# The state's product of a Mamba2 chunk in two parts and three passes, and a new division of the projection jobs

**Profile.** The page is one execution under the profiler, slowest core; times in us unless marked ns, Lnnn a source line. Parts: engine busy times, 40 slices in busy tenths (PEclk is TensorE's granted clock), DMA queues, the critical chain, the costliest instruction groups (busy, mean ns, idle before and its releaser), DMA issues. The chain is left out here.

```text
span 1787.5 us, 27028 instructions
## 1 busy us (share of the span) xinstructions
PE 1736.0 (97%) x10204; PEld 1396.3 (78%) x10204; DVE 1371.6 (77%) x1648; ACT 1134.2 (63%) x1490; POOL 891.3 (50%) x643
## 2 busy tenths in 40 slices
PE   8889999999999999999999999999999999899998
PEld 7668888887878788777888787878887888677587
DVE  4688887888888888788888888888888888664173
ACT  4766757676676677675767667666767675652040
POOL 3345555455555655455645555565545555444050
PEclk9999999999999999999999999999999999999999
DMA  5653535353534534444635354453434353533040
GB/s 164 184 151 105 177 107 175 101 163 97 160 113 118 169 116 148 130 146 130 199 107 163 100 158 113 121 166 116 148 113 148 105 179 106 160 99 115 6 115 24
DMA packets 167345, 233.00 MB, mean 130 GB/s; under 512 B 26320, under 2 KB 98640, under 8 KB 167216
## 3 DMA queue, kind: packets, MB, share of 16 engines
q1 hardware_dynamic: 167216, 231.28, 42.8%
HBM read 224.94 MB, written 6.29 MB: 129 GB/s over the span
## 5 line engine op out<-in xcount | busy, mean ns | idle before, releaser
L1160 PE MATMUL ring<-hid,w 128*128 128x512 f32 (+1 forms) x3984 | 964.3, 396 | 10.4 <-DVE hid L1067 2.9
L1160 PEld LDWEIGHTS ring<-hid,w 128*128 128x128 f32 (+1 forms) x3984 | 738.6, 188 | 182.9 <-issue 27.9
L532 POOL TENSOR_TENSOR w<-w_room,w 128x512 fp32r<-128x512 f32 (+1 forms) x332 | 427.2, 1294 | 459.0 <-ACT w L639 457.6
L826 DVE SCALAR_TENSOR_TENSOR cacc<-ring,cpar,cacc 128x511 f32<-128x511 f32 (+2 forms) x480 | 358.8, 748 | 221.5 <-ACT cacc L649 209.1
L649 ACT ACTIVATE cacc<-ring,cpar 128x512 f32<-128x512 f32 x160 | 123.8, 774 | 216.7 <-PE ring L1160 213.1
L639 ACT ACTIVATE w<-w_room 128x512 fp32r<-128x512 f32 (+1 forms) x332 | 204.6, 619 | 18.1 <-DMA w_room<-ffn_up 10.6
L717 ACT ACTIVATE E<-E 128x1024 f32<-128x1024 f32 x128 | 135.1, 1056 | 101.5 <-DVE E L909 100.9
L657 ACT ACTIVATE xc<-cacc 128x512 f32<-128x512 f32 x160 | 100.9, 631 | 117.3 <-DVE cacc L826 117.2
L909 DVE TENSOR_TENSOR E<-E,pM 128x1024 f32<-128x1024 f32 x128 | 155.2, 1213 | 5.3 <-DMA E<-cs_rows 3.6
L568 POOL TENSOR_TENSOR yhl<-y,yhl 128x1024 fp32r<-128x1024 f32 x64 | 153.7, 2401 | 0.0
L917 DVE TENSOR_TENSOR E<-E,pM 128x1024 f32<-128x1024 f32 x128 | 149.9, 1212 | 0.0
(11 more groups left out here) (125 smaller groups left out, 2118.2 us busy)
## 6 DMA issues: line engine op xcount, KB each, us to landing
w_room<-w_pieces SPq DMA_DIRECT2D x288, 256.0 KB, 3.0
E<-cs_rows SPq DMA_DIRECT2D x128, 512.0 KB, 4.8
wo_room<-w_out SPq DMA_DIRECT2D x64, 512.0 KB, 5.5
ecsb<-ecs_rows SPq DMA_DIRECT2D x96, 256.0 KB, 4.4
w_room<-ffn_gate SPq DMA_DIRECT2D x20, 256.0 KB, 3.5
w_room<-ffn_up SPq DMA_DIRECT2D x20, 256.0 KB, 3.2
acc<-hid_rows SPq DMA_DIRECT2D x8, 256.0 KB, 4.1
stat_rows<-wo_room SPq DMA_DIRECT2D x1, 2048.0 KB, 8.1
```

Source lines behind the costliest of these rows:

```text
L532: pool.tensor_tensor(w[:, k, 1, :, 0:r], w_room[:, k, 1, :, 0:r], w[:, k, 0, :, 0:r].bitcast(F32), ALU.subtract).then_inc(w_lo, 1)
L826: dve.scalar_tensor_tensor(out=o, in0=bank(job)[:, 0:S - d], scalar=cpar[:, u % 2, t, TAPS - 1 - d:TAPS - d], in1=o, op0=ALU.mult, op1=ALU ...
L1160: mm = pe.matmul(bank(job)[0:r, :], w[:, wslot(job), x, k, 0:r], hid[:, v, k, :], start=(i == 0), stop=(i == len(passes) - 1))
```

**Old kernel.**

| | before |
|---|---|
| time, median of 3 runs | 1787.95 us |
| profiled execution, own time | 1789.35 us |
| its span | 1787.5 us |
| TensorE (PE) busy | 1736.0 us, 97% |
| VectorE (DVE) busy | 1371.6 us, 77% |
| ScalarE (ACT) busy | 1134.2 us, 63% |
| GpSimd (POOL) busy | 891.3 us, 50% |
| mean granted TensorE clock | 0.994 |

**Task.**

```python
proj = hidden_states @ in_proj_w.T                      # gate, x|B|C, dt
xBC = silu(causal_conv4(xBC_t) + conv_b)
xdt = xc * dtc[..., None]
scores = einsum('bclhn,bcshn->bchls', Cc, Bc) * Lmat
Ydiag = einsum('bchls,bcshp->bclhp', scores, xdt)
decay_states = exp(cs[..., -1:] - cs)
states = einsum('bclhn,bchl,bclhp->bchpn', Bc, decay_states, xdt)   # per chunk
new = carry * chunk_decay + st                                      # over the chunks
Yoff = einsum('bclhn,bchpn,bchl->bclhp', Cc, prev, exp(cs))
yg = (Ydiag + Yoff + x * D) * silu(gate)
out = yg * rsqrt(mean(yg ** 2) + EPS) * norm_w @ out_proj_w.T
```

**Modification.** The state's product of steps q = 0 and q = 2 gets two parts (B transposed: bT_parts; decayed x: xds_hi and xds_lo, which share room with y and xds) and three fp32r passes, and moves behind project_out on TensorE and behind add_out on VectorE. The rounding is a copy on ScalarE, the rest a subtraction on GpSimd. The step q = 1 keeps the fp32 product; VectorE there takes the exponents and two pieces of scale_wo ahead of the state. The sum of squares moves into project_out, behind its first pass. The jobs of a unit are divided otherwise among the steps.

```diff
+        def in_parts(n):
+            return n % CPB in (0, 2)
...
-                c = [[0, 1, 2], [3], [4, 5, 6], [7, 8, 9]][q]
-                g = [[0, 1], [2, 3, 4], [5, 6], [7]][q]
+                kinds = [[("c", 0), ("c", 1), ("g", 0), ("c", 2), ("g", 1)],
+                         [("g", 2), ("g", 3), ("g", 4), ("g", 5)],
+                         [("c", 3), ("g", 6), ("c", 4), ("c", 5)],
+                         [("c", 6), ("c", 7), ("c", 8), ("c", 9), ("g", 7)]][q]
...
-                if q == 1:
-                    kinds = [("c", c[0]), ("g", g[0]), ("g", g[1]), ("g", g[2])]
-                elif q == CPB - 1:
-                    kinds = [("c", c[0]), ("g", g[0]), ("c", c[1]), ("c", c[2])]
-                else:
-                    kinds = [("c", c[0]), ("g", g[0]), ("c", c[1]), ("g", g[1]), ("c", c[2])]
...
+            def decayed_x_rest(n):                       # GpSimd, between the splits of j[1] and j[2]
+                pool.wait_ge(xh_done, kX(n) + 1)
+                pool.tensor_tensor(xds_lo[:, :, :], xds[:, :, :], xds_hi[:, :, :].bitcast(F32), ALU.subtract
+                                   ).then_inc(xl_done, 1)
...
+            def decayed_x_rounded(n):                    # ScalarE, between evacuate(j[1]) and evacuate(j[2])
+                act.wait_ge(xds_done, kS(n) + 1)
+                if n:
+                    act.wait_ge(y_lo, n)
+                    act.wait_ge(sq_done, n)
+                act.activation(xds_hi[:, :, :], xds[:, :, :], ACT.Copy).then_inc(xh_done, 1)
...
+                if in_parts(n):                          # VectorE, b_and_c
+                    dve.tensor_copy(bT_parts[:, 0, :], bt_ps).then_inc(bt_hi, 1)
+                    dve.wait_ge(bt_hi, kX(n) + 1)
+                    dve.tensor_tensor(bT_parts[:, 1, :], bt_ps, bT_parts[:, 0, :].bitcast(F32), ALU.subtract
+                                      ).then_inc(bt_out, 1)
...
-                if q < CPB - 1:                          # VectorE, the step
+                if q == 1:
+                    exponents(n + 1, 1)
+                    scale_wo(u, 0, 2)
+                if q == 1:
                     state(n)
-                if n + 1 < NS:
+                    scale_wo(u, 2, XT)
+                elif n + 1 < NS:
                     exponents(n + 1, 1)
-                if q == 1:
-                    scale_wo(u, 0, XT)
                 if n:
                     mean_square(n - 1)
                 scores(n)
                 if n:
                     add_out(n - 1)
+                if in_parts(n):
+                    state(n)
...
                 for t in range(XT):                      # TensorE, project_out
                     pe.matmul(bank(job)[:, :], yhl[:, 0, t, :], wo[:, 0, t, :], start=(t == 0), stop=False)
+                square_sum(n)
...
+            def state_in_parts(n):
+                pe.wait_ge(xh_done, kX(n) + 1)
+                pe.wait_ge(bt_out, kS(n) + 1)
+                pe.wait_ge(xl_done, kX(n) + 1)
...
+                for h in range(2):
+                    for x, v in ((xds_hi, 0), (xds_hi, 1), (xds_lo, 0)):
+                        mm = pe.matmul(pA[:, h * 512:(h + 1) * 512], bT_parts[:, v, :],
+                                       x[:, h * HALF:(h + 1) * HALF, :].rearrange("p a b -> p (a b)"),
+                                       start=(x is xds_hi and v == 0), stop=(x is xds_lo))
+                mm.then_inc(st_mm, 1)
...
-                if q < CPB - 1:                          # TensorE, the step
+                if q == 1:
...
                 if late(n):
                     run(j[3])
                 if n:
-                    square_sum(n - 1)
                     project_out(n - 1)
+                if in_parts(n):
+                    state_in_parts(n)
```

More of the change, by code:

```diff
@@ L76, in build @@
         xdt = sb("xdt", [P, HG, HD])
-        xds = sb("xds", [P, HG, HD])
+        xds_lo, xds = sb_shared(("xds_lo", [P, HG, HD], F32R), ("xds", [P, HG, HD], F32))
         xD = sb("xD", [P, XT, P])
-        y = sb("y", [P, XT, P])
+        xds_hi, y = sb_shared(("xds_hi", [P, HG, HD], F32R), ("y", [P, XT, P], F32))
         prev = sb("prev", [P, HG, HD])
@@ L87, in build @@
         triu = sb("triu", [P, P])
-        bT = sb("bT", [P, P])
+        bT_parts, bT_pair = sb_shared(("bT_parts", [P, 2, P], F32R), ("bT_pair", [P, 2, P], F32))
         red = sb("red", [P, P])
@@ L101, in build @@
         cb_ps, bt_ps, cbm, cs_ps = pM[:, 0:P], pM[:, P:2 * P], pM[:, 2 * P:3 * P], pM[:, 3 * P:3 * P + CPB * HG]
+        bT = bT_pair[:, 0, :]
         wo_raw = wo_room[:, 1, :, :]
@@ L175, in build @@
         xds_done = sem("xds_done")
+        xh_done = sem("xh_done")
+        xl_done = sem("xl_done")
         xd_done = sem("xd_done")
@@ L178, in build @@
         cb_out = sem("cb_out")
+        bt_hi = sem("bt_hi")
         bt_out = sem("bt_out")
@@ L233, in kD, with kX @@
             return 2 * (n // CPB) + min(max(n % CPB - 1, 0), 2)
+        def in_parts(n):
+            return n % CPB in (0, 2)
+        def kX(n):
+            return 2 * (n // CPB) + (n % CPB + 1) // 2
         def heads(col):
@@ L259, in jobs_of @@
             if u + 1 < U:
-                c = [[0, 1, 2], [3], [4, 5, 6], [7, 8, 9]][q]
-                g = [[0, 1], [2, 3, 4], [5, 6], [7]][q]
+                kinds = [[("c", 0), ("c", 1), ("g", 0), ("c", 2), ("g", 1)],
+                         [("g", 2), ("g", 3), ("g", 4), ("g", 5)],
+                         [("c", 3), ("g", 6), ("c", 4), ("c", 5)],
+                         [("c", 6), ("c", 7), ("c", 8), ("c", 9), ("g", 7)]][q]
                 if n == 0:
                     return [[("c", 1, 0)], [], [("c", 1, 1)], [], [("c", 1, 2)]]
-                if q == 1:
-                    kinds = [("c", c[0]), ("g", g[0]), ("g", g[1]), ("g", g[2])]
-                elif q == CPB - 1:
-                    kinds = [("c", c[0]), ("g", g[0]), ("c", c[1]), ("c", c[2])]
-                else:
-                    kinds = [("c", c[0]), ("g", g[0]), ("c", c[1]), ("g", g[1]), ("c", c[2])]
                 parts = [[(k, u + 1, t)] for k, t in kinds]
+                if n == CPB * (G - 1) - 1:
+                    return parts[:3] + [parts[3] + parts[4], []]
                 return parts + [[]] * (5 - len(parts))
@@ L418, in _ @@
             sp.dma_start(triu[:, :], tri).then_inc(const_in, 16)
-            sp.dma_start(bT[:, :], last_row).then_inc(const_in, 16)
+            sp.dma_start(bT, last_row).then_inc(const_in, 16)
             sp.dma_start(ident[:, :], identity).then_inc(const_in, 16)
@@ L603, in _ @@
                     y_rest(n - 1)
-                for job in j[1] + j[2]:
+                for job in j[1]:
+                    split_after(job)
+                if in_parts(n):
+                    decayed_x_rest(n)
+                for job in j[2]:
                     split_after(job)
@@ L772, in _ @@
                 evacuate(j[1])
+                if in_parts(n):
+                    decayed_x_rounded(n)
                 evacuate(j[2])
@@ L886, in finish_y @@
                     dve.wait_ge(y_lo, n)
+                dve.wait_ge(st_mm, kS(n + 1))
                 dve.tensor_tensor(y[:, :, :], tview(pB), sg[:, u % 2, :, q * P:(q + 1) * P], ALU.mult
@@ L894, in b_and_c @@
                 dve.wait_ge(st_mm, kS(n))
-                if q < CPB - 1:
-                    dve.tensor_copy(bT[:, :], bt_ps).then_inc(bt_out, 1)
+                if in_parts(n):
[3 more added lines that the diff above has]
+                                      ).then_inc(bt_out, 1)
+                elif q < CPB - 1:
+                    dve.tensor_copy(bT, bt_ps).then_inc(bt_out, 1)
             def group_sums(u):
@@ L1210, in run, with square_sum @@
                         down_split(job)
+            def square_sum(n):
+                pe.wait_ge(red_done, n + 1)
+                pe.matmul(pB[:, 0:1], red[:, :], ones[:, :], start=True, stop=True).then_inc(ssq_mm, 1)
             def project_out(n):
@@ L1227, in project_out @@
                 mm.then_inc(out_mm, 1)
-            def square_sum(n):
-                pe.wait_ge(red_done, n + 1)
-                pe.matmul(pB[:, 0:1], red[:, :], ones[:, :], start=True, stop=True).then_inc(ssq_mm, 1)
             def x_by_token(n):
@@ L1248, in x_by_token @@
                 mm.then_inc(xt_mm, 1)
+            def state_in_parts(n):
+                pe.wait_ge(xh_done, kX(n) + 1)
+                pe.wait_ge(bt_out, kS(n) + 1)
+                pe.wait_ge(xl_done, kX(n) + 1)
+                if n % CPB:
+                    pe.wait_ge(yo_done, kO(n) + 1)
+                else:
+                    pe.wait_ge(xdt_done, n + 1)
+                for h in range(2):
[4 more added lines that the diff above has]
+                mm.then_inc(st_mm, 1)
             for h in range(2):
@@ L1269, in _ @@
             for c in range(2):
-                mm = pe.matmul(pB[:, c * 512:(c + 1) * 512], bT[:, :], csf[:, c * 512:(c + 1) * 512],
```

(7 more changed lines are left out.)

**Predicted.** TensorE was taken to set the time, busy for 1736.0 of 1787.5 us. The sum 1788 - 14.3 (product) - 15 (scores wait) + 2 (new waits) = 1760.7 was given as 1761 us, range 1751 to 1779.

**After the run.** The edit hardly moved the run time (-0.17%).

The changed kernel takes 1787.3 us (median of 22 runs, 1785.24 to 1790.08) against 1789.82 us for the kernel before (22 runs beside it). The ratio is 0.9983, 95% interval 0.9977 to 0.999: faster by 0.17%, 2.5 us by the medians, where 1761 us had been forecast.

What follows compares the result with a forecast made beforehand.

Steps and rivals of the forecast that it cites:

- No new wait in the fourth step: Fourth step: despite a fourth c job, a gate job behind it gives TensorE 2.9 us more before it needs the scores.
- The product in three passes saves 14.3 us: State product on TensorE: three fp32r passes take 0.741 us a half against 0.964, over 64 halves in 32 steps.
- Most of the wait for the scores in the second step goes, 15 us: Second step: losing its only c job frees VectorE of 2.31 us of taps, so 15 of TensorE's 17.1 us wait go.
- 2 us for waits behind the late copy: ScalarE's copy waits for GpSimd late in the third step, delaying the next evacuation, state and transposes; 2 us allowed.
- the way to 1805 us: Late copy holds ScalarE and VectorE 1.5 us in each of 32 steps, all reaching TensorE: 48 us back; slower overall 0.09.

**Why the prediction was wrong.**

The forecast was 1761 us, 27 us less than before; the changed kernel took 1787.3 us, 0.17% less than before (ratio 0.9983). The main cause is a wait that the forecast did not have, some 16 of the 25 us by which it was off: the new division puts a convolution job into the second place of the first and of the fourth step, VectorE takes its taps (2.31 us) ahead of the reduction for the sum of squares, and TensorE waits for this reduction inside project_out. With the reduction alone moved ahead of these taps the kernel took 1772.6 us, 15 us less than the changed kernel.

**"No new wait in the fourth step": failed.** The forecast asked only whether the scores, at the end of a step, would be in time. They are. But VectorE works in order, and the first thing behind the new taps that TensorE needs is the sum of squares, in the middle of the step. The move of this sum behind the first pass of project_out gave it 1.82 us of room, the length of that pass; the taps used up more. By the starts in the trace the wait costs 0.80 us in a first step and 0.30 us in a fourth: 14 x 0.80 + 15 x 0.30 = 15.7 us. So the larger share, 11.2 us, falls into the first step, whose second place gets a convolution job as well: there the forecast put the wait at nothing without a reason. TensorE's wait rows show only 8.7 us. They count idle time from the modelled end of the last matmul (0.54 us in a first step, nothing in most fourth steps), and leave out some 0.1 us by which the sum of squares itself is longer behind a wait.

**"The product in three passes saves 14.3 us": right in kind, its size too large.** It was 0.223 us a half, from busy sums (0.964 us of fp32 against three times 0.247 us). From start to next start, the fp32 product takes 1.71 us and the six passes 1.39 us; a step gains 0.31 us and 32 steps 9.9 us. With fp32 put back at the same place the kernel took 1798.1 us, 10.8 us more. The busy sums of the changed kernel even have the six passes dearer than fp32 (1.036 against 0.964 us a half). The Trainium skill, Perfetto Trace Analysis, section Identifying the Most-Contended Engine, says that the busy share of matmuls is not a good measure of how close a kernel is to roofline, because pipelined instructions look smaller in the trace. In the records of this case they look larger: the six passes of a step have 2.05 us of records in 1.39 us.

**"Most of the wait for the scores in the second step goes, 15 us": right in kind, at 11 us.** The second step is 0.73 us shorter, 15 x 0.73 = 11 us. 0.32 us of the wait stayed because the change also starts two pieces of the output weights' scaling ahead of the state, where GpSimd splits weights at the same time: the two pieces took 3.21 us there and not 1.4 us. With all eight pieces behind the state the second step lost these 0.32 us as well, and the kernel took 1784.1 us.

**"2 us for waits behind the late copy" and the way to 1805 us (its terms, 1788 - 14.3 - 15 + 48, give 1806.7): not seen in the steps that repeat from unit to unit.** With the old division, and the copy, the subtractions and the later state all in place, the kernel took 1778.1 us; the third step is 0.31 us shorter than before, the full gain of the product. In the changed kernel the late state is only just in time in a third step: it ends at 438.30 us in one of them and the transposes start at 438.55. Where the steps do not repeat, the waits are there. The very first product in parts waits 4.66 us for GpSimd's subtraction. In the third step of the first sequence's last unit, where VectorE also takes a layer norm, the transposes wait 1.20 us for the late state:

```profile
97.27 0.70 PE L1299 MATMUL pA<-xds_hi,bT_parts 128*128 128x512 f32 x2 [4.66 <-POOL xds_lo L568]
...
828.60 0.71 PE L1285 MATMUL pA<-ident,xc 64*128 64x64 f32 x16 [1.20 <-DVE prev L974]
```

The sum by what was measured is -9.9 - 11 + 15.7 = -5.2 us; the profiled spans differ by -1.8 us. The 3.4 us between them lie in the units whose steps are not the repeated ones. By the starts of the diagonal products, the last two units of the first sequence, with its layer norms, take 4.5 us more than the sum has for them. The last unit of all takes 1.9 us less, and the rest makes 0.7 us more. The waits of 1.20 us for the late state and of 1.23 us for the sum of squares, in the third and fourth step of the first sequence's last unit, are part of the 4.5 us; what makes up the others was not tested.

**What to carry to other kernels.**

When jobs are moved between steps, follow each engine's program order from the moved job to the next result that another engine waits for, not only to the end of the step: a job that fits the step's total can still stand ahead of a small result that is needed early. Cost a matmul variant from start to next start, in the place where it runs, and not from its busy sum. Filling an idle slot need not be a gain when the work that fills it shares something with what another engine does at that moment.

**What the runs showed of the hardware.**

VectorE and GpSimd held each other up here, with instructions that both have two inputs in SBUF. A scaling piece on VectorE (128x512) took 1.51 and 1.78 us beside two splits on GpSimd and 0.74 us without them. In the second step of the changed kernel, each instruction by itself:

```profile
405.26 1.28 POOL L541 TENSOR_TENSOR w<-w_room,w 128x512 fp32r<-128x512 f32 x1
405.58 1.51 DVE L999 SCALAR_TENSOR_TENSOR wo<-wo_room,chp,wo 128x512 fp32r<-128x512 f32 x1
406.50 1.75 POOL L541 TENSOR_TENSOR w<-w_room,w 128x512 fp32r<-128x512 f32 x1
407.01 1.78 DVE L999 SCALAR_TENSOR_TENSOR wo<-wo_room,chp,wo 128x512 fp32r<-128x512 f32 x1
...
410.51 0.74 DVE L999 SCALAR_TENSOR_TENSOR wo<-wo_room,chp,wo 128x512 fp32r<-128x512 f32 x1
```

The times fit turns and not a slower pace side by side. The first split is not slowed (1.28 us; 1.30 us with the pieces moved away), though a piece begins 0.32 us behind it. That piece ends 0.55 us after the split does, the second split ends 1.16 us after the piece, and the second piece 0.54 us after the second split. Moving the pieces by 2 us in time restored both engines. The Trainium skill, SBUF — State Buffer, section Who interferes with whom, says that a VectorE instruction with two SBUF inputs contends with a GpSimd instruction that reads SBUF, and calls the port pair that they share an exclusive lock. These traces agree with both: the means over two instructions (1.6 us a piece, 1.49 us a split) hide the turns.
